# Two-branch attention block with expert routing: keys and values from one latent transpose over half the rows each, pooling in two column groups, VectorE's expert pick spread over the step

## What was changed

The two 64-feature halves of the latent (one for each 128 rows) stand side by side in one 128-column tile, which one transpose turns. Rows 0 to 63 of the result belong to the first half of the batch, rows 64 to 127 to the second, and the weights for keys and values lie in both halves of the partitions. One matmul of 64 rows and 256 columns makes keys and values of a half together; one half goes to m1, the other to m0. The gain and bias of the latent are applied by ScalarE as it copies the transpose out, in place of a prepared bias row. Each pooling matmul writes only the 32 landmarks of its half of the batch, in its own columns of the array. On VectorE the choice of the expert and the slot numbers are cut into four pieces at four places in the step. Several instructions move: soft_sum, landmark_out, the scatter, the second softmax exponential, both transposes of maxima, l0 and rank.

```diff
-        lat = two("lat", [P, T, P])
-        latT = two("latT", [L + 1, S])
+        lat = two("lat", [P, T, L])
+        latT = two("latT", [P, P])
...
@@ gpsimd, step
                 if there(s + 1):
+                    rope_k(s + 1, g_)
                     soft_k(s + 1, g_)
-                    rope_k(s + 1, g_)
-                if there(s - 3):
-                    scatter_waits(s - 3, 0)
...
                     yln_pow(s + 2, f)
+                if there(s - 3):
+                    scatter_waits(s - 3, 0)
+                    scatter(s - 3, w, 0)
+                    scatter_waits(s - 3, 1)
+                    scatter(s - 3, w, 1)
+                if there(s + 2):
                     rope_q(s + 2, f)
...
@@ scalar
+            def kv_copy(b, p, i):
+                act.wait_ge(kv_filled, 2 * b + 2)
...
+                for t, bank in ((1, m1), (0, m0)):
+                    copy(kraw[p][:, t, :], bank[:, 0:D]).then_inc(k_ready, 1)
+                    copy(head_slots(vals[i][:, t, :, :], 0, HD),
+                         bank[:, D:2 * D].rearrange("p (j i d) -> p j i d", i=2, d=HD)).then_inc(v_ready, 1)
+            def latT_copy(b, p):
+                act.wait_ge(latT_filled, b + 1)
+                act.activation(latT[p][:, :], m0[:, 0:P], ACT.Identity, scale=ln_g[:, 0:1], bias=ln_b[:, 0:1]).then_inc(latT_ready, 1)
...
-                    k_copy(G, g_)
-                    v_copy(G, (r + 1) % 4)
+                    kv_copy(G, g_, (r + 1) % 4)
                 early_exp(3)
-
+                if there(G):
+                    soft_exp(G, g_, 1)
+
+                early_exp(4)
                 if there(A):
                     evac(A, mT_filled, mT_ready, mT[1][:, :], m1h[0:PARTS * HG * T, 0:P], 2, 1)
-                early_exp(4)
...
+                late_exp(4)
+
                 if there(M):
                     evac(M, mT_filled, mT_ready, mT[0][:, :], m1h[0:PARTS * HG * T, 0:P], 2, 0)
-                late_exp(4)
...
@@ vector, step (pick is cut after its first instruction, place after its second)
-                if there(G):
-                    soft_sum(G, g_)
                 reduce(0, 0)
...
                 reduce(0, 1)
+                if there(G):
+                    soft_sum(G, g_)
...
-                if there(W):
-                    place(W, w)
...
                 reduce(0, 4)
+                if there(W):
+                    pick_rest(W, w)
                 reduce(0, 5)
                 if there(M):
                     split_max(M, 0)
                 reduce(1, 0)
+                if there(W):
+                    place(W, w)
...
                     aggregate(ybn[f], ymv[f], ymv_ready)
                     latent_base(F_, f)
-
+                if there(W):
+                    place_rest(W, w)
+
+                if there(G):
+                    landmark_out(G, g_, (r + 1) % 4)
                 if there(A):
                     pv_norm(A, (r + 1) % 2, 0)
                 reduce(1, 2)
                 if there(F_):
                     latent(F_, f)
-                if there(G):
-                    landmark_out(G, g_, (r + 1) % 4)
...
@@ tensor
-                for t in range(T):
-                    ins = pe.transpose(m0[:, t * P:(t + 1) * P], lat[p][:, t, :], ident[:, :])
-                ins.then_inc(latT_filled, 1)
+                pe.transpose(m0[:, 0:P], lat[p][:, :, :].rearrange("p t l -> p (t l)"), ident[:, :]).then_inc(latT_filled, 1)
+            def kv_(b, p):
+                pe.wait_ge(latT_ready, b + 1)
                 pe.wait_ge(l0_ready, 2 * b)
-                for t in range(T):
-                    ins = mm(m1[:, t * D:(t + 1) * D], latT[p][:, t * P:(t + 1) * P], wkv[:, D:2 * D])
-                ins.then_inc(v_filled, 1)
+                pe.wait_ge(mT_ready, past(2 * b - 3))
+                for t, bank in ((1, m1), (0, m0)):
+                    rows_ = slice(t * L, (t + 1) * L)
+                    mm(bank[:, 0:2 * D], latT[p][rows_, :], wkv[rows_, :]).then_inc(kv_filled, 1)
...
             def oT_(b, p):
                 pe.wait_ge(o_ready, 2 * b + 2)
-                pe.wait_ge(slot_ready, past(5 * b - 3))
...
             def mT_(b, g):
                 if g == 0:
-                    pe.wait_ge(mid_ready, upto(b + 2, B))
+                    pe.wait_ge(l0_ready, upto(2 * b + 4, 2 * B))
...
                 else:
-                    pe.wait_ge(v_ready, b + 3)
+                    pe.wait_ge(v_ready, 2 * (b + 2) + 1)
...
                 for t in range(T):
-                    mm(m1[:, 0:D], pool4[:, t, :], kh[p][:, t, :], start=(t == 0), stop=(t == T - 1))
+                    landmarks = slice(t * L // T, (t + 1) * L // T)
+                    mm(m1[landmarks, 0:D], pool4[:, t, landmarks], kh[p][:, t, :])
...
                 chunk(0, 0)
                 exps(0, 3)
+                chunk(0, 1)
+                exps(0, 4)
                 if there(A):
                     mT_(A, 1)
-                if there(W):
-                    rank_(W, w)
-                chunk(0, 1)
-                exps(0, 4)
                 vals_(0, 0)
...
                 if there(G):
                     mid_(G, g_)
+                if there(W):
+                    rank_(W, w)
                 chunk(1, 0)
                 exps(1, 3)
                 if there(F_):
                     projA(F_, f, 0)
-                if there(M):
-                    mT_(M, 0)
+                if there(G):
+                    l0_(G, g_)
                 if there(A):
                     pvT_(A, 0)
                 chunk(1, 1)
                 exps(1, 4)
                 vals_(1, 0)
+                if there(M):
+                    mT_(M, 0)
                 if there(F_):
                     projA(F_, f, 1)
-                if there(G):
-                    l0_(G, g_)
```

More of the change, by code:

```diff
@@ L63, in build @@
         wb = sb("wb", [P, D + L])
-        wkv = sb("wkv", [L + 1, 2 * D])
-        ln_g = sb("ln_g", [L, 1])
-        ln_b = sb("ln_b", [L, L + 1])
+        wkv = sb("wkv", [P, 2 * D])
+        ln_g = sb("ln_g", [P, 1])
+        ln_b = sb("ln_b", [P, 1])
         n1w = sb("n1w", [P, 1])
@@ L209, in build @@
         moe_loaded = sem("moe_loaded")
-        bias_ready = sem("bias_ready")
         x_loaded = (sem("x_loaded0"), sem("x_loaded1"), sem("x_loaded2"), sem("x_loaded3"))
@@ L229, in build @@
         latT_ready = sem("latT_ready")
-        k_filled = sem("k_filled")
-        v_filled = sem("v_filled")
+        kv_filled = sem("kv_filled")
         pvs_ready = sem("pvs_ready")
@@ L285, in build @@
         bias_ready_v = sem("bias_ready_v")
-        lnb_filled = sem("lnb_filled")
         gate_filled = sem("gate_filled")
@@ L405, in _ @@
                 sp.dma_start(t[tuple(slice(None) for _ in t.shape)], dram[n]).then_inc(w_loaded, 16)
-            sp.dma_start(wkv[0:L, :], dram["wkv"]).then_inc(w_loaded, 16)
+            sp.dma_start(wkv[:, :], dram["wkv"]).then_inc(w_loaded, 16)
             load_x(1, 1)
@@ L472, in rope_k @@
             def rope_k(b, p):
-                pool.wait_ge(k_ready, b + 1)
+                pool.wait_ge(k_ready, 2 * b + 2)
                 pool.wait_ge(qrope_ready, 2 * b + 2)
@@ L523, in step @@
                 if there(s + 1):
+                    rope_k(s + 1, g_)
                     soft_k(s + 1, g_)
-                    rope_k(s + 1, g_)
-                if there(s - 3):
-                    scatter_waits(s - 3, 0)
                 if there(s + 2):
                     ln_pow(s + 2, f)
-                if there(s - 3):
-                    scatter(s - 3, w, 0)
                 if there(s + 1):
                     parts(s + 1, g_)
-                if there(s - 3):
-                    scatter_waits(s - 3, 1)
                 if there(s - 2):
                     finish(s - 2, o_, (r - 2) % 4)
-                if there(s - 3):
-                    scatter(s - 3, w, 1)
-                if there(s - 2):
                     finish_row(s - 2, o_, (r - 2) % 4)
@@ L601, in copy @@
                 return act.activation(dst, src, ACT.Copy, scale=scale)
-            def k_copy(b, p):
-                act.wait_ge(k_filled, b + 1)
+            def kv_copy(b, p, i):
+                act.wait_ge(kv_filled, 2 * b + 2)
                 act.wait_ge(krope_ready, past(2 * (b - 1)))
-                copy(kraw[p][:, :, :], m0[:, 0:S].rearrange("p (t n) -> p t n", t=T)).then_inc(k_ready, 1)
-            def v_copy(b, i):
-                act.wait_ge(v_filled, b + 1)
                 act.wait_ge(pv_filled, past(2 * (b - 3)))
-                for t in range(T):
-                    ins = copy(head_slots(vals[i][:, t, :, :], 0, HD),
-                               m1[:, t * D:(t + 1) * D].rearrange("p (j i d) -> p j i d", i=2, d=HD))
-                ins.then_inc(v_ready, 1)
+                for t, bank in ((1, m1), (0, m0)):
[5 more added lines that the diff above has]
```

(57 more changed lines are left out.)

## The computation

```python
xn = _layernorm(x)
# branch 1, landmark attention (softmax over the 128 features)
q = softmax(xn @ Wq + bq); k = softmax(xn @ Wk + bk); v = xn @ Wv + bv
kl = k.reshape(B, 64, 4, 128).mean(axis=2)             # 64 landmarks, pooled over 4 rows
out1 = (q @ kl.T) @ ((kl @ k.T) @ (k * v))
# branch 2, latent attention with 16 heads of 8, then a mixture of 4 experts
y = rmsnorm(xn, norm1_w)
latent = layernorm(y @ Wdkv.T, ln_g, ln_b)             # 64 features
k = rope(latent @ Wuk.T); v = latent @ Wuv.T; q = rope(y @ Wq.T)
x1 = xn + softmax(causal(q @ k.T / sqrt(8))) @ v @ Wo.T
z = rmsnorm(x1, norm2_w)
top = argmax(z @ gate_w.T + gate_b)                    # one expert of four for each row
out2 = x1 + relu(z @ W1[top].T + b1[top]) @ W2[top].T + b2[top]
result = x + out1 + out2
```

## The kernel as it stood

| | |
|---|---|
| time, median of 3 | 516.66 us |
| the profiled execution: time, span | 514.44 us, 512.7 us |
| busy over the span: TensorE, its weight loads, VectorE, ScalarE, GpSimd | 437.2, 330.8, 338.2, 298.9, 284.4 us |
| busy from 204 to 228 us, same order | 22.95, 16.35, 18.47, 15.69, 14.97 us of 24 |
| one step, by the second transpose of maxima (200.62 to 223.69 us) | 23.07 us |
| transposes of the latent, two for each batch | 32, mean 308 ns |
| granted TensorE clock, span | 0.964 |

### Its profile

The page is one execution under the profiler, slowest core; times in us unless marked ns, Lnnn a source line. Parts: engine busy times, 40 slices in busy tenths (PEclk is TensorE's granted clock), DMA queues, the critical chain, the costliest instruction groups (busy, mean ns, idle before and its releaser), DMA issues. The chain is left out here.

```text
span 512.7 us, 14201 instructions
## 1 busy us (share of the span) xinstructions
PE 437.2 (85%) x4597; PEld 330.8 (65%) x4597; DVE 338.2 (66%) x1121; ACT 298.9 (58%) x866; POOL 284.4 (55%) x428
## 2 busy tenths in 40 slices
PE   0576899999999999999999999999988820999993
PEld 0255676776776666776776666776756510999993
DVE  4436778686878778686878778686776332566662
ACT  0243566666766666666766666666645611777871
POOL 4255455646557574846557574846523331477774
PEclk9997999999999999999999999999999965899997
DMA  7615434234251524244252524234251323333330
GB/s 199 128 28 121 110 81 107 74 77 131 50 147 46 128 75 107 77 94 130 52 135 58 129 74 108 80 81 121 50 143 30 105 103 82 96 99 105 106 87 18
DMA packets 42604, 48.31 MB, mean 94 GB/s; under 512 B 8833, under 2 KB 35526, under 8 KB 42028
## 3 DMA queue, kind: packets, MB, share of 16 engines
q1 hardware_dynamic: 36828, 37.71, 29.4%
q0 software_dynamic: 2656, 6.31, 3.5%
q10 hardware_dynamic: 3056, 3.48, 3.1%
HBM read 31.73 MB, written 15.55 MB: 92 GB/s over the span
## 5 line engine op out<-in xcount | busy, mean ns | idle before, releaser
L864 DVE TENSOR_REDUCE nmax<-ps_max 128x2 f32<-128x512 f32 (+1 forms) x192 | 130.3, 686 | 76.6 <-PE ps_max L1128 75.0
L644 ACT ACTIVATE prob<-ps_exp 128x512 f32<-128x512 f32 x192 | 114.9, 600 | 60.3 <-PE ps_exp L1128 59.9
L1128 PE MATMUL ps_max<-kst,qst 128*128 128x128 bf16 (+1 forms) x768 | 76.2, 221 | 6.4 <-DMA kst<-k_parts 5.3
L1128 PE MATMUL ps_exp<-qst,kst 128*128 128x128 bf16 (+1 forms) x768 | 75.1, 219 | 0.2 <-DMA qst<-mT 0.2
L1128 PE MATMUL ps_pv<-prob,vals 128*32 128x128 f32 (+1 forms) x1024 | 67.9, 338 | 0.0
L1128 PEld LDWEIGHTS ps_max<-kst,qst 128*128 128x128 bf16 (+1 forms) x768 | 57.4, 100 | 13.7 <-DMA kst<-k_parts 6.2
L442 POOL TENSOR_TENSOR kh<-eqk,sk 128x256 f32<-128x256 f32 x16 | 9.8, 614 | 87.4 <-DVE sk L854 87.4
L1128 PEld LDWEIGHTS ps_exp<-qst,kst 128*128 128x128 bf16 (+1 forms) x768 | 55.0, 98 | 3.1 <-issue 0.4
L518 POOL DMA_INDIRECT by_expert<-rows,slot_u x32 | 33.7, 1052 | 29.0 <-DVE slot_u L940 24.0
L1128 PE MATMUL ps_max<-mask,ident 128*128 128x150 bf16 (+1 forms) x192 | 48.2, 251 | 0.0
L1128 PE MATMUL ps_exp<-mask,ident 128*128 128x150 bf16 (+1 forms) x192 | 48.2, 251 | 0.0
(11 more groups left out here) (176 smaller groups left out, 1039.8 us busy)
## 6 DMA issues: line engine op xcount, KB each, us to landing
qst<-q_parts SPq DMA_DIRECT2D x96, 96.0 KB
kst<-k_parts SPq DMA_DIRECT2D x96, 96.0 KB
tile_in<-by_expert SPq DMA_DIRECT2D x35, 128.5 KB, 2.1
q_parts<-part SPq DMA_DIRECT2D x16, 192.0 KB
k_parts<-part SPq DMA_DIRECT2D x16, 192.0 KB
x_in<-in_x SPq DMA_DIRECT2D x16, 128.0 KB, 2.3
q_parts<-part SPq DMA_DIRECT2D x16, 128.0 KB
prob<-in_w SPq DMA_DIRECT2D x2, 1024.0 KB, 4.8
```

The lines of the kernel that those rows point to most:

```text
L644: act.activation(dst, src, ACT.Exp).then_inc(exp_ready, 1)
L864: dve.tensor_reduce(dst, src, axis=AX.X, op=ALU.max, negate=True).then_inc(max_read, 1)
L1128: return pe.matmul(o_, lhsT, rhs, start=start, stop=stop)
```

## On the chip

New time over old: 1.089, so slower.

The change makes the kernel slower: 563.66 us (median of 4 runs, 558.61 to 566.55) against 516.96 us for the kernel before measured beside it, a ratio of 1.089 (95% interval 1.081 to 1.098). The forecast was 520 us. The profiled execution after has a span of 564.8 us, against 512.7.

What follows compares the result with a forecast made beforehand. TensorE was taken to bound the sixteen-batch loop (23.07 us a step); 1.9 us added less 1.4 removed gave 0.5 a step, 7 us over 14 steps, less perhaps 3 at start and drain: 520 us, range 505 to 527.

Steps and rivals of the forecast that it cites:

- The work removed: TensorE's loop: one latent transpose fewer 0.2 us, keys and values 0.2, overlapping pooling passes 0.3; sum 0.7 us a batch.
- The waits removed: TensorE's loop: row maxima stop waiting for ScalarE's value copy, attention-output transpose for the expert pick; 0.7 us a step.
- The wait added for landmark_out: First maxima transpose: waits for landmark_out behind a 2.5 us VectorE chain, against 0.75 us of TensorE work; 1.7 us a step.
- The wait of the landmark branch's query transpose for ScalarE's later copy: Landmark branch: query transpose waits for a maxima copy moved behind two exponentials and the second softmax half; 0.2 us a step.
- The sum: TensorE's loop: 1.9 us of waits added, 1.4 us removed; 0.5 us slower a step, 7 us over 14 full steps.
- Start and drain: Outside the full steps: less work and no bias product give back perhaps 3 us.
- The strongest way to the other side: Loop: VectorE reaches landmark_out before TensorE needs it, hiding 1.7 us; about 1.2 us less a step, 499 us; chance faster 0.36.

## Afterwards

### Why the forecast had the direction and missed the size

The main cause: the change lets the transpose of the group 0 row maxima wait for landmark_out. The maxima's copy is issued on SyncE ahead of the seven loads that bring the next step's query and key stacks, so the delay is paid twice, by TensorE at the transpose and again at the next step's first chunk. With only that order put back (l0, the maxima's transpose and copy, landmark_out) and all else of the change kept, the kernel took 518.3 us instead of 563.7; the kernel before takes 517.0.

- *The work removed, 0.7 us a step.* Right. Over 14 steps, by the lengths of their rows, keys and values fell from 15.4 to 10.4 us busy, the pooling from 10.0 to 5.4, the latent's transposes from 6.1 to 4.7; the product with half the landmark rows rose from 5.5 to 6.8. That is 9.7 us, 0.7 us a step. Rows overlap, so the engine's busy time is the harder test: with the order put back and the clock at its upper level, ten steps are busy 215.3 us instead of 221.7, 0.6 us a step.
- *The waits removed, 0.7 us a step.* Right: the waits of the maxima for the value copy (6.3 us) and of the output transpose for the slot numbers (4.0 us) are gone.
- *The wait added for landmark_out, 1.7 us a step.* Right in place and nearly in size: 21.3 us in 15 waits, 1.4 us each. The chain on VectorE was forecast at 2.5 us and lasts 2.25; the cast of the slots, taken at 0.46 us, was 0.17 in the step read.
- *The wait of the landmark branch's query transpose for ScalarE's later copy, 0.2 us a step.* 4.7 us in 9 waits over about 14 steps, 0.3 us a step.
- *The sum, 0.5 us a step.* This step failed, not in a term but by one left out. It ended the delayed maxima at TensorE's own wait and did not follow their copy further. The wait for the key stacks rose from 5.3 to 25.4 us, 20 us in all. With that copy issued from ScalarE's queue instead, no matmul waited for the stacks and the kernel took 543.9 us, 20 us less. In the profiled executions TensorE is then idle 15.4 us less and, with the same 4515 passes, busy 8.7 us less, so a part of the 20 us is the clock.
- *A second term left out: the scatters.* The change puts the two scatters right behind each other, just as the stack loads go out. On the kernel before, the changed order alone cost 12 us (528.4 us) with 6.4 us of stack wait; with the scatters moved as well it took 544.5 us with 20.2 us. The same scatters cost little where the order is the old one, in the 518.3 us above: there the first starts 1.6 us behind the first stack load in the step read, and in the steps with scatters the first chunk comes 5.8 to 6.5 us after the last key load of its group.
- *Start and drain, 3 us given back.* Not seen: the first maxima matmul starts 1.5 us later than before, and from the last one to the end it takes 114.0 us instead of 115.0.
- *The clock, not in the forecast.* The longer waits let TensorE's clock fall: the mean granted clock is 0.935 instead of 0.964. The shortfall (one less the clock, times the span) is 36.7 us against 18.5, some 18 us in which busy time grows although the work shrank; the 14.2 us more of busy time are of that size. It is a consequence of the waits: with the order put back the mean is 0.966, and the same 4515 passes are busy 433.0 us instead of 451.4. Of the 47.2 us between these two profiled executions, 18.4 us are thus busy time at the lower clock and 28.8 us idle time. The Trainium skill, "TensorE: Matmul & The Clock Gate", section "Part 1: The HAM clock gate", says that the clock follows how busy the engine has been; the rows agree, since TensorE was busy 1.41 of 4 us before the fall to 1.2 GHz.
- *The strongest way to the other side, VectorE reaching landmark_out in time.* It does not: the transpose waits in all 15 steps. Its 499 us lay below the stated range as well. And even with the wait gone the kernel is not faster: the later copy of the maxima (8.8 us), the slot numbers (6.5) and VectorE's reductions (5.8) hold TensorE up in small waits.

Open: from 544.5 us with order and scatters to 563.7 us with the whole change. Three small operations for the slot numbers ahead of landmark_out may make 4.8 us of it (558.8 us with them behind it, a gain that is not clear of the noise). The rest, 14 us or more, was not taken apart; the shorter work makes the stacks due sooner and the clock is lower, but neither was tried by itself.

### What to carry to other kernels

When an instruction gets a new wait, follow what it releases on every queue, not only on its own engine: a transfer issued in order behind it is late by the same time, and a loop that closes through it pays for the wait a second time. Before moving work, read from the trace how much time lies between a transfer's last issue and its first reader; here 3.5 us were enough in most steps of one kernel, and in none once other transfers ran beside, when the loads took 4.1 to 6.6 us. Work saved on the busiest engine was worth nothing here even with the long waits gone (518.3 against 517.0 us), as its shorter list exposed new small ones.

### What the runs showed of the hardware that was not expected

- Work on two row halves of the array seems to overlap. Four passes of 256 columns over 64 rows, two for each half, took 0.70 us, less than four of 192 columns over all 128 rows in the same step (0.86 us). The Trainium skill, "TensorE: Matmul & The Clock Gate", section "Measured speedup vs the span model", lists a speed-up of 3.07 for four matmuls of 32 rows side by side; no run here has two of 64 by themselves, and whether it is the overlap or the fewer rows that made these passes short was not tried.
- Transfers issued by GpSimd make those of SyncE land later: with only GpSimd's two scatters moved, to right ahead of the stack loads, the first chunk ran 4.1 to 6.6 us after the issue of its last key load (median 4.8), instead of 3.2 to 4.8 (median 3.6). The Trainium skill, "DMA: Bandwidth & Descriptors", section "Issuing engines are not separate DMA queues", says that transfers of all issuing engines run on the same 16 DMA engines and interleave; the stack wait, 6.4 us without and 20.2 us with the scatters close by, agrees.
- A single issue of a 96 KB load on SyncE, 0.36 us as a rule, took up to 2.11 us in some steps of the changed kernel; the one of 2.11 us began 1.5 us after the start of the second scatter (210.90 us). A scatter is not needed for it: the kernel before has one of 1.57 us, at 101 us, before its first scatter. What held them was not tried.
